# A tile's expert probability: a small DMA in place of a product and a sum, and tanh one slot earlier

**Trace summary.** One profiled execution on the slowest core, in us unless ns is written; L12 is line 12 of the kernel. 1 busy time (PEld: TensorE's weight loads), 2 busy tenths in 40 slices (PEclk: granted clock), 3 DMA queues, 4 the chain that ended last, 5 costly groups with the idle time before them and its releaser, 6 DMA issues. The chain is left out here.

```text
span 4191.0 us, 89377 instructions
## 1 busy us (share of the span) xinstructions
PE 3820.1 (91%) x24432; PEld 2875.0 (69%) x24432; DVE 3298.0 (79%) x4298; ACT 3114.5 (74%) x5465; POOL 2877.5 (69%) x2357
## 2 busy tenths in 40 slices
PE   6888899989999899998999989998999989999875
PEld 4665677766777667776677666776677766777642
DVE  6996589974999659995799758997599975999522
ACT  6995489944999359983699647995599945999311
POOL 4996189952999339992599717996289943999201
PEclk9999899999999899999999999999899999999888
DMA  4112034430444214442244413444144421444145
GB/s 140 54 53 66 15 130 151 153 115 34 143 150 155 79 56 151 150 138 67 88 152 151 135 47 111 152 150 126 40 130 151 153 97 53 149 150 138 61 172 180
DMA packets 181985, 480.57 MB, mean 115 GB/s; under 512 B 23056, under 2 KB 25872, under 8 KB 165264
## 3 DMA queue, kind: packets, MB, share of 16 engines
q1 hardware_dynamic: 169360, 435.86, 31.8%
q0 software_dynamic: 12416, 42.21, 3.0%
HBM read 407.67 MB, written 61.93 MB: 112 GB/s over the span
## 5 line engine op out<-in xcount | busy, mean ns | idle before, releaser
L1427 POOL TENSOR_TENSOR hC<-hs,c_bc 128x512 f32<-128x512 f32 x2048 | 2548.0, 1312 | 172.7 <-DVE hs L1221 163.6
L1221 DVE TENSOR_TENSOR_SCAN hs<-dA,ps 128x512 f32<-128x512 f32 x2048 | 2356.2, 1202 | 81.0 <-PE ps L581 66.6
L866 ACT ACTIVATE dA<-dtT,a_neg 128x508 f32<-128x508 f32 x2048 | 1419.1, 710 | 29.2 <-issue 15.2
L906 ACT ACTIVATE v_tok<-x1T,b_tok 128x512 f32<-128x512 f32 x2048 | 1406.3, 712 | 38.5 <-PE ps L581 37.2
L581 PE MATMUL ps<-ident,v_tok 128*128 128x128 f32 x8192 | 1246.7, 275 | 83.9 <-DVE hs L1221 66.0
L581 PEld LDWEIGHTS ps<-ident,v_tok 128*128 128x128 f32 x8192 | 969.3, 141 | 499.7 <-issue 264.4
L570 PE MATMUL ps<-ident,hC 128*128 128x128 f32 x8192 | 1246.9, 275 | 46.8 <-POOL hC L1427 13.3
L570 PEld LDWEIGHTS ps<-ident,hC 128*128 128x128 f32 x8192 | 945.6, 140 | 118.0 <-POOL hC L1427 112.7
L490 PE MATMUL ps<-w_gu,x2T 128*128 128x512 f32 x1216 | 618.8, 608 | 0.8 <-DVE acc L1113 0.8
L1443 POOL TENSOR_TENSOR v_tok<-alibi,negm 128x2048 f32<-128x2048 f32 x32 | 144.5, 4514 | 397.8 <-DVE hs L1274 330.8
L507 PE MATMUL ps<-w_down,hT 128*128 128x512 f32 x548 | 279.9, 600 | 8.0 <-ACT hT L840 8.0
(11 more groups left out here) (167 smaller groups left out, 3122.6 us busy)
## 6 DMA issues: line engine op xcount, KB each, us to landing
c_bc<-c_dram SPq DMA_DIRECT2D x512, 256.0 KB, 3.4
w_gu<-in_gu SPq DMA_DIRECT2D x128, 1024.0 KB, 7.0
w_down<-in_down SPq DMA_DIRECT2D x118, 512.0 KB, 3.9
xg<-xs_dram SPq DMA_DIRECT2D x120, 260.0 KB, 3.7
ys_dram<-pbc SPq DMA_DIRECT2D x110, 256.0 KB, 3.4
x_raw<-in_x SPq DMA_DIRECT2D x8, 1024.0 KB, 6.1
dA<-in_ctx SPq DMA_DIRECT2D x8, 1024.0 KB, 5.3
uT<-k_one SPq DMA_DIRECT2D x128, 64.0 KB, 2.0
```

Of the source, the lines that this page charges most:

```text
L866: act_fn(dA[:, c, :, 1:P], dtT[:, c, :].rearrange("p (b t) -> p b t", b=GB)[:, :, 1:P], ACT.Exp, scale=a_neg[:, c, bass.ds(n, 1)]).then_in ...
L906: act_fn(v_tok[:, slot, b, :], u_tok[:, b, :], ACT.Copy, scale=b_tok[:, b, bass.ds(n, 1)]).then_inc(v_act, 1)
L1221: v.tensor_tensor_scan(hs[:, c, :], dA[:, c, :, :].rearrange("p b t -> p (b t)"), bank(4 + (DC * j + c) % 3), 0.0, ALU.mult, ALU.add).then ...
L1427: g_.tensor_tensor(hC[:, c, :], hs[:, c, :], c_bc[:, j % AHEAD, :], ALU.mult).then_inc(hc_done, 1)
```

**Starting point.**

- measured, median of 3: 4204.9 us (4197.53 to 4205.03)
- profiled execution: 4192.68 us, its span 4191.0 us
- TensorE busy: 3820.1 us, 91%
- VectorE busy: 3298.0 us, 79%
- ScalarE busy: 3114.5 us, 74%
- GpSimd busy: 2877.5 us, 69%
- GpSimd's subtraction that ends the mask `owner`: 3.6 us, x8
- DMA: 480.57 MB, mean 115 GB/s
- packets under 512 B: 23056 of 181985

**Task.**

```python
logits = x @ router_w                                  # 8 experts
top_val, top_idx = jax.lax.top_k(logits, 2)
probs = zeros_like(logits).at[arange(T)[:, None], top_idx].set(sigmoid(top_val))
xin = probs.T[:, :, None] * x[None]
gate, up = jnp.split(einsum('etd,edf->etf', xin, gate_up_w), 2, axis=-1)
h = silu(gate) * up
combined = shared + einsum('eti,eid->etd', h, down_w).sum(axis=0)
```

**Modification.** SyncE loads, for each tile, the one column of `xs_dram` that belongs to the tile's expert (128 rows, 4 bytes each) into `p_half`, which now has a column for each of the three tile buffers. The load is issued behind that of the tile's gate and up weights, in the tail behind that of its rows. GpSimd's product and VectorE's sum are gone, as is the mask `owner` that they used; in its place GpSimd has a 128x1 product before the scatter. ScalarE's tanh stands behind its slot 10, not 11.

```diff
-        owner = sb("owner", [P, TILES + 1, E])
+        turn_on = sb("turn_on", [P, 1])
-        p_own = sb("p_own", [P, E])
-        p_half = sb("p_half", [P, 1])
+        p_half = sb("p_half", [P, TPR])
+            def load_p(tile, q, e):
+                rows = xs_dram.rearrange("(t p) d -> t p d", p=P)[tile]
+                sp.dma_start(p_half[:, q:q + 1], rows[:, bass.ds(e + (D - 1), 1)],
+                             allow_slow_non_contiguous=True).then_inc(p_in[q], 16)
...
                         load_gu((q + 1) % TPR, e)
+                        load_p(tile + 1, (q + 1) % TPR, e)
...
                     load_rows(tile + TPR, q)
+                    load_p(tile + TPR, q, e)
...
-                if s == 11:
-                    act.wait_ge(ph_done, t + 1)
-                    tanh(u, 7, p_half[:, 0:1])
+                if s == 10:
+                    act.wait_ge(p_in[q], 16 * (g * ROUNDS + r + 1))
+                    tanh(u, 7, p_half[:, q:q + 1])
...
-                if s == 5:
-                    dve.wait_ge(p_picked, t + 1)
-                    v.tensor_reduce(p_half[:, :], p_own[:, :], AX.X, ALU.add).then_inc(ph_done, 1)
                 if s == 9:
-                    dve.wait_ge(ph_done, t + 1)
-                    glu(u, 7, p_half[:, 0:1])
+                    dve.wait_ge(p_in[q], 16 * (g * ROUNDS + r + 1))
+                    glu(u, 7, p_half[:, q:q + 1])
...
-                v.tensor_tensor(owner[:, :, :], tiles, first_tile[:, :].unsqueeze(1).to_broadcast([P, TILES + 1, E]), ALU.is_ge)
...
-                g_.tensor_tensor(owner[:, :, :], owner[:, :, :], past, ALU.subtract).then_inc(owner_done, 1)
+                g_.tensor_tensor(turn_on[:, :], ones[:, 0:1], ones[:, 0:1], ALU.mult)
...
-            def pick_p(g, r, q):
-                ...
-                g_.tensor_tensor(p_own[:, :], xg[:, q, D:],
-                                 owner[:, bass.ds(r * TPR + q, 1), :].rearrange("p a e -> p (a e)"),
-                                 ALU.mult).then_inc(p_picked, 1)
```

More of the change, by code:

```diff
@@ L229, in decoder_layer_kernel @@
         xT_done = sem("xT_done")
-        p_picked = sem("p_picked")
-        owner_done = sem("owner_done")
-        ph_done = sem("ph_done")
+        p_in = [sem(f"p_in{q}") for q in range(TPR)]
         m_done = sem("m_done")
@@ L345, in head @@
                         load_gu(0, e)
+                        load_p(0, 0, e)
             def round_(i, r, ffn, last):
@@ L435, in _ @@
             last_down(1, e)
+            load_p(1, 1, e)
             sp.wait_ge(gu_ready, u0)
@@ L439, in _ @@
             load_gu(2, e)
+            load_p(2, 2, e)
             sp.wait_ge(d_ready, u0 + 1)
@@ L1036, in last_step @@
                 u = G * UNITS + GB + r * TPR + q
-                act.wait_ge(ph_done, t + 1)
-                tanh(u, 1 + q, p_half[:, 0:1])
+                act.wait_ge(p_in[q], 16 * (G * ROUNDS + r + 1))
+                tanh(u, 1 + q, p_half[:, q:q + 1])
                 copy_h(u, 4)
@@ L1368, in last_step @@
                 u = G * UNITS + GB + r * TPR + q
[L1369 to L1372, removed]
+                dve.wait_ge(p_in[q], 16 * (G * ROUNDS + r + 1))
+                glu(u, 1 + q, p_half[:, q:q + 1])
                 dve.wait_ge(last_ys_out[q], 16 * (r + 1))
@@ L1409, in scatter_rows @@
                                           x1p[:, m % GB, :], None).then_inc(xs_out, 16)
-            def pick_p(g, r, q):
-                pool.wait_ge(xg_in[q], 16 * (g * ROUNDS + r + 1))
-                pool.wait_ge(h_done, g * UNITS + GB + r * TPR + q)
-                pool.wait_ge(owner_done, g + 1)
-                g_.tensor_tensor(p_own[:, :], xg[:, q, D:],
-                                 owner[:, bass.ds(r * TPR + q, 1), :].rearrange("p a e -> p (a e)"),
-                                 ALU.mult).then_inc(p_picked, 1)
             def times_c(i, n, j, c, n_block):
@@ L1437, in group @@
                         for c in range(DC):
-                            if ffn and j % 4 == 1 and c == 0:
-                                pick_p(i - 1, r, j // 4)
                             times_c(i, HN + r * RN + j, j, c, 1 + r * TPR + j // 4)
@@ L1472, in _ @@
             group(GROUPS - 1, True, more=False)
-            with pool.Fori(0, ROUNDS) as r:
-                for q in range(TPR):
-                    pick_p(GROUPS - 1, r, q)
             for q in range(TPR):
```

**Estimate beforehand.** With all four compute engines nearly full, the cycle setting the slot rate was taken as the bound; gains of 20 us for tanh and 2 us for the mask led to 4183 us, range 4162 to 4204.

**After the run.** Faster: a run takes 0.52% less time than it did.

| | before | after |
|---|---|---|
| measured, median of 20 each | 4201.18 us (4186.72 to 4208.72) | 4176.52 us (4171.03 to 4192.23) |
| ratio | | 0.9948, 95% interval 0.9938 to 0.9957 |
| profiled execution, its span | 4192.68, 4191.0 us | 4176.47, 4174.8 us |
| packets under 512 B | 23056 | 40336 |

The account below looks back on a forecast made before the run.

Parts of the forecast that it names:

- the 0.21 us product and the 0.13 us sum: Removed per tile in the rounds from GpSimd and VectorE: given no gain, as both engines have slack there.
- the new transfer: 128 four-byte pieces per tile, issued about a tile ahead: nobody waits; adverse case 0.3 us per tile for held-up loads.
- the tail: Last 15 tiles: TensorE waits 1.19 us for a tile's rows, not the sum; tile time stays or grows a little.
- tanh's gain: In the rounds, tanh one slot earlier removes waits of 2.2 us in 200; 24 us to be had, 20 counted.
- ceiling: In the rounds, no gain can exceed ScalarE's idle 3.1 us in 200, 34 us in all.
- ScalarE's copy end at 657.37: In the rounds, tanh one slot earlier follows this copy, so it is done well before 658.87.
- GpSimd's subtraction in eight sorts: GpSimd's mask takes 3.6 us in eight sorts, of which 2 us were counted as gain.

**Why the prediction was right in direction and size, and where it was not.**

**The main cause.** The part of the gain that is shown is tanh's place. VectorE waited 0.23 us per tile for tanh before the gate (2.2 us in 200). The wait lay on the path that sets the rate of the rounds, and one slot earlier on ScalarE removed it. With that move alone, and the product and sum kept, a tile took 20.74 us instead of 20.82, exactly as with the whole change; with the transfer alone it stayed at 20.82. That is 105 x 0.078 = 8.2 us of the measured 21.8. The rest lies outside the rounds: some 5 us in and behind the sorts, and some 6 us go with a higher mean clock, as told below.

**What was right.** The forecast gave nothing for the 0.21 us product and the 0.13 us sum, since both engines had idle time beside them: the move of tanh alone, with both kept, had the full gain of the rounds. The forecast said that nobody waits for the new transfer. It took 3.1 to 8.4 us from issue to landing, 6.7 in the median, but is issued about a tile (19.3 us) ahead of the gate, and the rounds with it alone kept their length. The Trainium skill ("DMA: Bandwidth & Descriptors", section "Anatomy of one DMA") puts a fixed cost of about 2.0 us on a transfer whatever its size; it states this for GpSimd's path. Here 512 bytes on SyncE's queue never took less than 3.1 us, and the measured time decides; it holds whatever the transfer spent behind the loads issued ahead of it, such as the 1024 KB of weights with 7.0 us in the median. The forecast said the tail (the last group's 15 tiles, with no scan beside them) stays, or grows a little: its 14 tiles took 101.2 and 101.3 us before, and 97.8, 98.9, 100.3 and 102.2 us in four traces with the new tail, a spread as large as any gain, so nothing is shown against it.

**What failed: the size of tanh's gain.** It was put at 20 of 24 us, nearly the whole wait, with ScalarE's idle 3.1 us in 200 (34 us) as ceiling. Measured: 8.2 us. The ceiling was not one engine's idle time but a cycle through two. ScalarE waits for TensorE's transposes of slot 8 (of the 16 scan slots of a tile), then works 8.08 us without a gap up to its copy of the turned gate output. TensorE starts the down products 0.13 us behind that copy and needs 12.40 us to the next slot-8 transposes, which ScalarE sees 0.13 us later. That sums to 20.74 us, so no more than 0.08 of the 0.23 us could be had. With the copy moved one slot earlier on top of the change, ScalarE's stretch was 1.2 us shorter, the tile fell to 20.49 us and the kernel to 4157.35 us. The old timeline showed this cycle too: there the copy ended 0.27 us ahead of the down products (642.18 and 642.45 us), only 0.14 us more than a hand-over takes. Of these 0.14 us 0.08 came, as TensorE's stretch was 12.40 us after the change and 12.32 before. A slip without effect: the forecast has ScalarE's copy end at 657.37, which is where its next instruction starts; the copy of 656.76 lasts to 657.47, and tanh had room behind it all the same.

The Trainium skill ("Perfetto Trace Analysis", section "Optimization Strategy") advises to find the gaps on the engine that should be saturated and who ends them. The 0.30 us gap of ScalarE at slot 8, ended by TensorE, was that hint; it grew to 0.44 us after the change instead of closing.

**What was small.** The forecast took 2 us for GpSimd's subtraction in eight sorts. It went from 0.46 us to a product of 0.19, and in group 2 the scatter starts 0.61 us behind the start of the sort's last instruction and not 0.86; no run shows that the time follows this. What shortened the sort is VectorE's comparison for the same mask, for which the forecast had nothing: the chain from `slot` to `owner_i` went from 0.92 to 0.71 us, 1.7 us over 8 groups. The two numbers are alike by chance.

**What the forecast did not have, and what stays open.** The forecast took 22 us off the 4204.9 us known then, and 21.8 were measured. That these agree is luck, since the tanh term of 20 gave 8.2 and what made up for it was not in the sum.

Of the stretch from a sort to the first tile's gate, groups 2 to 6 took 51.1 to 51.5 us before and 50.5 to 50.7 after at a full clock, some 3 us in all. The kernels with half the change each (50.0 to 50.9) have it too, so its cause is not isolated. With 8.2 and 1.7 that makes 13 us.

The other 9 (5 to 13 by the interval) are no accident of one session: the ratio came out at 0.9948 and again at 0.9953, with 0.9996 for an unchanged copy of the kernel before. Most of them go with TensorE's mean granted clock. It was 0.9606 in 26 executions of the kernel after and 0.9583 in 51 of the kernel before, and 0.001 less of it goes with 2.46 us more, which makes some 6 us. At one and the same clock the kernel after is by estimate 14.7 us shorter than before, the one with tanh moved alone 10.5 and the one with the transfer alone 4.4. So 13 of 14.7 us are named, and the halves add up, which the timed ratios (0.9966, 14 us off, for either half) do not show. Some 2 us stay without a place.

Why the clock is higher stays open. The 8 us less of rounds, at a full clock, would lower the mean, and by under 0.0001. Both halves of the change have the higher clock (0.9603 and 0.9612), while it was 0.9577 with the copy moved besides and 0.9567 with only unused transfers added. Single traces do not help: the same code took 155.4 to 161.6 us from last tile to sort in groups 1 to 6 as the mean clock went from 0.92 to 0.86, and the first group's sort ended between 519.0 and 527.7 us in traces of the unchanged kernels.

**What to carry to other kernels.**

Where all engines are over 95% busy, a wait that is removed pays only until the next cycle through the engines binds. Before pricing it, add up each closed path of busy stretches and hand-overs: here two paths stood 0.08 us apart, and 0.23 us was on offer. Small work beside idle time costs nothing (0.34 us per tile here), while one slot's order on a full engine moved 0.08 us and another's 0.26 us. Where the clock differs between executions, compare small differences at equal clock: the two parts of this change read 14 us each by their timed ratios, and by estimate 10.5 and 4.4 at one clock.

**What was not expected of the hardware.**

The length of a tile repeats to 0.01 us over 105 tiles and over separate executions, so a change of 0.08 us in 20.8 is plain in one trace while single execution times of one kernel spread over 20 us. That spread goes with the granted clock between the rounds: the same stage of 748 matmul entries took 155.7 us at a mean clock of 0.92 and 161.6 at 0.87, while the rounds ran at 1.00. Over whole executions it goes with most of the spread: time and mean clock of 51 executions of the kernel before correlate at -0.93, 2.3 us for 0.001. A second semaphore wait ahead of a VectorE instruction, already fulfilled, seems to have cost 0.11 us (a gap of 0.38 us instead of 0.27); it was not isolated.
